# Scan layer: the softplus sum as one accumulating transfer per chunk, and ten of 32 products du*B on GpSimd

### What does this kernel compute?

```python
dt = jax.nn.softplus(dt_r @ W_dt.T + b_dt)
A = -jnp.exp(A_log)

def step(state, inp):
    dt_t, B_t, C_t, u_t = inp
    dA = jnp.exp(dt_t[:, :, None] * A)
    state = dA * state + dt_t[:, :, None] * B_t[:, None, :] * u_t[:, :, None]
    y = jnp.einsum('bin,bn->bi', state, C_t)
    return (state, y)
```

### What was edited?

The constants: GpSimd makes du*B in ten steps of 32, at other places than before, and DT_STEPS has five entries. The first of these steps issues one transfer from GpSimd that adds all four blocks of sp_e to dt, and signals 16 when it has landed; the other four make du. ScalarE and GpSimd wait for the whole transfer where they waited for single blocks. GpSimd also increments a semaphore that nothing waits for (s_passed), and two of ScalarE's semaphores become one.

```diff
-    POOLED = (2, 4, 6, 8, 10, 15, 17, 19)
+    POOLED = (1, 4, 6, 9, 12, 16, 18, 21, 23, 26)
...
-    DT_STEPS = (25, 26, 27, 28, 29, 30, 31, 31)
+    DT_STEPS = (25, 28, 29, 30, 31)
...
                     if cb == 0 and c is not None:
-                        act.wait_ge(s_dt, c * IB + IB)
+                        act.wait_ge(s_dt, c * 16 + 16)
...
                 if k % NS == 0:
-                    act.wait_ge(s_dt, c * IB + (2 if k == 0 else 4))
+                    act.wait_ge(s_dt, c * 16 + 16)
...
             def dt_step(c, par, i):
 
-                cb = i // 2
-                if i % 2 == 0:
+                if i == 0:
                     pool.wait_ge(s_softplus, c + 1)
-                    nc.gpsimd.tensor_tensor(dt[:, par, cb, :], dt[:, par, cb, :], sp_e[:, cb, :], ALU.add).then_inc(s_dt, 1)
+                    pool.sem_inc(s_passed, 1)
+                    nc.gpsimd.dma_start(dt[:, par, :, :].rearrange("p a n -> p (a n)"), sp_e[:, :, :].rearrange("p a n -> p (a n)"),
+                                        accum_op=ALU.add).then_inc(s_dt, 16)
                 else:
-                    pool.wait_ge(s_dt, c * IB + (cb + 1))
+                    cb = i - 1
+                    pool.wait_ge(s_dt, c * 16 + 16)
                     nc.gpsimd.tensor_tensor(du[:, par, cb, :], dt[:, par, cb, :], u[:, par, cb, :], ALU.mult).then_inc(s_du, 1)
```

More of the change, by code:

```diff
@@ L850, in mamba @@
         s_silu, s_parts, s_hi, s_softplus = m.sem("silu"), m.sem("parts"), m.sem("hi"), m.sem("softplus")
-        s_tail, s_keep, s_sp1 = m.sem("tail"), m.sem("keep"), m.sem("softplus_exp")
+        s_keep, s_sp1 = m.sem("keep_or_tail"), m.sem("softplus_exp")
         s_dt, s_du = m.sem("dt"), m.sem("du")
@@ L857, in mamba @@
         s_bu, s_scan, s_carry, s_hc, s_ys = m.sem("bu"), m.sem("scanned"), m.sem("carried"), m.sem("hc"), m.sem("y_added")
-        s_yev = m.sem("y_gated")
+        s_yev, s_passed = m.sem("y_gated"), m.sem("pool_passed")
         block = ctx.enter_context(nc.Block())
@@ L1146, in tail @@
                 nc.scalar.activation(hs[:, :, 0:TAPS - 1], hs[:, :, T:T + TAPS - 1], ACT.Copy,
-                                     scale=keep_now[:, pn:pn + 1]).then_inc(s_tail, 1)
-                act.wait_ge(s_tail, c + 1)
+                                     scale=keep_now[:, pn:pn + 1]).then_inc(s_keep, 1)
+                act.wait_ge(s_keep, c * 2 + 2)
             def silu_u(c, pn):
@@ L1209, in body @@
                 nc.scalar.copy(keep_now[:, 1 - p:2 - p], keep_sb[:, bass.ds(c + 1, 1)]).then_inc(s_keep, 1)
-                act.wait_ge(s_keep, c + 1)
+                act.wait_ge(s_keep, c * 2 + 1)
                 for k in range(STEPS):
```

### Where does the old version spend its time?

How to read it: one execution, slowest core, us unless ns; L and a number is a source line. 1 busy time by engine, 2 the same in 40 slices (tenths; PEclk the granted TensorE clock), 3 DMA queues, 4 the chain that set the end, 5 groups by cost and what they waited for, 6 DMA issues and landing times. The chain is left out here.

```text
span 9724.2 us, 147314 instructions
## 1 busy us (share of the span) xinstructions
PE 8604.1 (88%) x39146; PEld 5441.9 (56%) x39250; DVE 7673.2 (79%) x9029; ACT 5636.7 (58%) x10400; POOL 6769.1 (70%) x3316
## 2 busy tenths in 40 slices
PE   8999998978898898888988888888899888888778
PEld 2774676645555555555555555555555555555557
DVE  7005201249999999999999999999999999999976
ACT  1222122346667776667776677766677766777542
POOL 0000000139999999999899999999998999999820
PEclk9999999989989988999899889889888989998899
DMA  0000001433333333333333333333333333333342
GB/s 25 13 13 26 9 13 45 139 98 104 107 104 107 105 104 103 108 105 105 105 104 107 106 106 105 104 104 108 106 103 105 103 108 105 106 103 106 94 146 69
DMA packets 582826, 884.28 MB, mean 91 GB/s; under 512 B 57203, under 2 KB 242519, under 8 KB 580967
## 3 DMA queue, kind: packets, MB, share of 16 engines
q1 hardware_dynamic: 582039, 874.93, 29.4%
HBM read 778.24 MB, written 96.47 MB: 90 GB/s over the span
## 5 line engine op out<-in xcount | busy, mean ns | idle before, releaser
L1351 POOL TENSOR_TENSOR mm_hc<-mm_h,mm_c 128x1024 f32<-128x1024 f32 x2048 | 4804.6, 2361 | 539.0 <-DVE mm_h L1301 503.7
L1301 DVE TENSOR_TENSOR_SCAN mm_h<-mm_da,mm_carry,mm_p_x 128x512 f32<-128x512 f32 x3072 | 3758.3, 1266 | 0.0
L1052 PE MATMUL mm_p_y<-mm_ident,mm_hc 128*128 128x128 f32 x16384 | 2505.8, 303 | 115.3 <-POOL mm_hc L1351 62.3
L1052 PEld LDWEIGHTS mm_p_y<-mm_ident,mm_hc 128*128 128x128 f32 x16384 | 2057.0, 155 | 695.0 <-issue 559.5
L1283 DVE TENSOR_TENSOR mm_p_x<-mm_du,mm_p_b 128x512 f32<-128x512 f32 x3072 | 1950.3, 681 | 134.0 <-issue 69.9
L1185 ACT ACTIVATE mm_da<-mm_dt,mm_a 128x512 f32<-128x512 f32 x3072 | 2044.1, 715 | 12.6 <-POOL mm_dt L1332 2.6
L1294 DVE TENSOR_TENSOR_SCAN mm_h<-mm_p_x,mm_carry,mm_bu 128x512 f32<-128x512 f32 x1024 | 1253.6, 1266 | 248.7 <-POOL mm_bu L1342 145.1
L1342 POOL TENSOR_TENSOR mm_bu<-mm_du,mm_b 128x1024 f32<-128x1024 f32 x512 | 1208.5, 2360 | 1.9 <-DMA mm_b<-bc 1.7
L1173 ACT ACTIVATE mm_p_x<-mm_dt,mm_a 128x512 f32<-128x512 f32 x1024 | 703.3, 691 | 810.9 <-DVE mm_h L1301 810.8
L1033 PE MATMUL mm_p_b<-mm_parts,mm_pick 48*128 48x512 bf16 x1536 | 656.5, 427 | 526.1 <-DVE mm_p_x L1283 524.8
L1191 ACT ACTIVATE mm_carry<-mm_h,mm_keep_now 128x2 f32<-128x2 f32 x2047 | 591.0, 289 | 777.2 <-DVE mm_h L1301 626.5
(11 more groups left out here) (232 smaller groups left out, 9534.3 us busy)
## 6 DMA issues: line engine op xcount, KB each, us to landing
mm_c<-bc SPq DMA_DIRECT2D x2048, 256.0 KB, 3.2
mm_b<-bc SPq DMA_DIRECT2D x512, 256.0 KB, 3.6
xn<-fc_xn SPq DMA_DIRECT2D x256, 128.0 KB, 2.1
mm_xn<-xn SPq DMA_DIRECT2D x64, 512.0 KB, 4.5
mix<-mm_out SPq DMA_DIRECT2D x128, 256.0 KB, 3.4
co_xo<-mix SPq DMA_DIRECT2D x128, 256.0 KB, 2.8
at_xT<-in_xT SPq DMA_DIRECT2D x4, 2048.0 KB, 10.8
at_xnow<-in_x SPq DMA_DIRECT2D x16, 512.0 KB, 4.4
```

The lines of the kernel that those rows point to most:

```text
L1052: mm = nc.tensor.matmul(y_block(tb, j), hc[:, k % HB, j, tb * P:(tb + 1) * P], ident_sb[:, :], is_transpose=True, start=False, stop=(k % N ...
L1301: nc.vector.tensor_tensor_scan(h[:, k % 4, j, :], da[:, k % 4, j, :], p_x[:, j, :], carry[:, p, k, j:j + 1], ALU.mult, ALU.add).then_inc(s ...
L1351: nc.gpsimd.tensor_tensor(hc[:, k % HB, :, :], h[:, k % 4, :, :], c_sb[:, k % CRING:k % CRING + 1, :].broadcast_to([P, 2, T]), ALU.mult).t ...
```

### How long did it take before?

| | us | share of the span |
|---|---|---|
| time, median of 3 runs (9732.23 to 9750.95) | 9736.31 | |
| the profiled execution: its time | 9726.04 | |
| the profiled execution: its span | 9724.2 | |
| TensorE (PE) busy | 8604.1 | 88% |
| VectorE (DVE) busy | 7673.2 | 79% |
| ScalarE (ACT) busy | 5636.7 | 58% |
| GpSimd (POOL) busy | 6769.1 | 70% |

### Faster or slower?

The kernel now needs 1.9% more time.

The changed kernel takes 9919.85 us (median of 4 runs, 9912.79 to 9940.07) against 9738.58 us before (median of 4): ratio 1.0186, 95% interval 1.0174 to 1.0198. It is slower by 181.3 us, 2.9 us for each of 63 chunk periods. 9540 us were forecast.

What follows compares the result with a forecast made beforehand. VectorE and GpSimd were taken to share the scan layer's limit. VectorE's 104.1 us busy plus 3.9 us waits made a 108.0 us chunk, 3.1 us less, 195 us over about 63 periods: 9540 us, range 9420 to 9750.

Steps and rivals of the forecast that it cites:

- VectorE and GpSimd share the limit: Scan layer, chunk of 111.1 us: VectorE busy 106.6 us and GpSimd 102.7 us, both taken as limiting.
- The work that moves: Two of 24 products du*B leave VectorE, 2.5 us a chunk less; GpSimd gains two products, loses four adds.
- The waits: VectorE's waits in a chunk, mostly on GpSimd's product bu, fall from 4.9 to 3.9 us as products spread out.
- The transfer: Adding 1024 KB to dt lands in about 10.8 us, just in time for GpSimd's need 10.4 us after issue.
- reading the destination counts as twice the bytes: Landing estimate for the 1024 KB adding transfer: 10.8 us, against about 6.6 us for a plain one.
- The way named as the strongest to a slower end: Transfer lands only after 20 us; GpSimd idles 12.9 us, its chunk becomes 116.2 us, the time about 10,060 us.

### Why was the prediction wrong?

**The main cause.** The change makes du*B on GpSimd in ten steps of a chunk instead of eight, and three of the ten are steps 21, 23 and 26. In such a step ScalarE writes the decay into the PSUM tile that the step before has just used, so it can't do so ahead; ordinary decays are made three steps ahead. At 21 to 26 these decays stand in ScalarE's program order behind the next chunk's softplus, and VectorE waits for them 2.0, 2.5 and 4.0 us, 8.5 us in every chunk. Over 63 chunks that is 536 us. Against it stand 147 us that VectorE's fewer products save, and about 237 us of waits that went, for GpSimd's product (2.2 us a chunk) and at step 15 (1.56 us). At other steps VectorE waits for ScalarE 1.0 us a chunk, 63 us, and ahead of its own products it is idle 32 us less; in all 536 - 147 - 237 + 63 - 32 = 183 us, where 181.3 us were measured. With the sum added by the transfer, the number kept at eight and only three steps moved, from 15, 17 and 19 to 21, 23 and 26, the kernel took 10038.80 us instead of 9649.27 us. With the Exp and Ln of the softplus left out the changed kernel took 9636.10 us instead of 9919.85 us, and the wait at step 26 was gone. The waits at 21 and 23 stayed there at 2.0 and 1.9 us: the trace shows their decays behind the softplus's Relu and Abs, and at step 21 behind 1.6 us in which ScalarE itself waits for TensorE, but no run took these away.

**VectorE and GpSimd share the limit: right for the kernel before, not for the one after.** VectorE's 1000 us held 959 us of work before and 912 us after. ScalarE, busy 58% of the span, became what VectorE waits for. An engine with much spare time held another up here, where its result can be made only at the last moment.

**The work that moves: right.** The forecast took 2.5 us a chunk off VectorE; the page of the changed kernel shows 146.7/64 = 2.3 us less (busy time 7526.5 us after 7673.2). GpSimd's product is still 2.36 us.

**The waits: the step that failed.** The forecast said that VectorE's waits fall from 4.9 to 3.9 us a chunk because the products are spread over the chunk; by the traces they rose from 5.0 to 10.1 us. It counted only the wait for GpSimd, and that did fall, from 2.3 to 0.1 us a chunk on its product bu. A further wait for ScalarE at the new steps stood in it at nothing, and the wait for ScalarE's decay rose from 1.6 to 9.5 us. The forecast called the 4.9 us mostly waits for GpSimd; in the 1000 us that it was read from, 22.6 of 44.5 us are. A row of the trace before warned of the rest: 13.3 of the 35.9 us before the scans of the eight steps ended on ScalarE, 1.5 us in each of nine chunks. The trace puts nearly all of it at step 15, three steps after ScalarE's Silu block at step 12 with its two table loads. What that row asked is where ScalarE's other block lies (the softplus, with Exp, Ln and two table loads, from step 20 to right after step 24) and whether a new step of GpSimd's falls into it or close behind; three do.

**The transfer: it lands in time, as forecast, and somewhat sooner.** The estimate was 10.8 us to landing and about 1 us of GpSimd's time; measured were 8.6 us (8.3 to 9.5) and 0.87 us. Within the chunks GpSimd was never idle for it; once, ahead of the first chunk, it was, for 6.1 us. With the transfer alone, at the old eight places, the kernel took 9649.27 us, 85 us less than before. That reading the destination counts as twice the bytes is not shown: no plain transfer of 1024 KB was run, and 8.6 us lies between the 6.6 us estimated for one and the 10.8 us. The way named as the strongest to a slower end, a landing after 20 us, did not come about. The Trainium skill (DMA: Bandwidth & Descriptors, Anatomy of one DMA — SWDGE (gpsimd) path) fits a transfer issued by GpSimd as 2.0 us plus its bytes at 436 GB/s. By that an estimate for 1024 KB is 4.4 us; this adding transfer took 8.6 us, so the measurement differs and decides.

**Not the TensorE clock.** The mean granted clock fell from 0.909 to 0.898 with the change, but the slowest kernel of all, with eight steps and three of them late, had 0.910, and the changed kernel without the Exp and Ln was 283.8 us faster at 0.900.

What was not tried is ten products at places clear of both ScalarE blocks; what that would take stays open. GpSimd kept up with ten at the present places: without the Exp and Ln (9636.10 us) VectorE waited for its product 0.5 us in all between 2200 and 8800 us.

### What carries over to other kernels?

Before a result is moved to an engine or a buffer that takes away its lead time, list by step what its producer does in program order, and what that waits for in its turn, and keep such steps out of the producer's long blocks: three steps in the wrong place cost 389.5 us here with no more work on any engine. A small steady wait in the trace before (1.56 us, once a chunk, on ScalarE) is worth placing in the chunk: it shows that a step put behind such a block waits. It does not give the price of a further one, which was 2.0 to 4.0 us here. Time parts of a change apart: the transfer alone gave a ratio of 0.9911 to the kernel before and the ten steps alone 1.0181, together 1.0186.

### What did the runs show of the hardware?

A transfer within SBUF that adds 1024 KB to its destination landed in 8.6 us beside other traffic of about 106 GB/s; plain loads of 512 and 2048 KB took 4.5 and 10.8 us in the kernel before. It replaced 4 x 1.27 = 5.1 us of GpSimd's work by 0.87 us.

ScalarE's change from Exp to Ln and back cost two table loads of 1283 ns a chunk, as the changed kernel's groups from 5000 to 6000 us show (the nine loads at L1165 and half of those at L1185; the other half follow Silu):

```profile
L1185 ACT ACT_TABLE_LOAD x18 | 23.1, 1283 | 0.3
...
L1165 ACT ACT_TABLE_LOAD x9 | 11.5, 1283 | 0.2
```

The Trainium skill (ScalarE: Activation LUTs, Table sets: the hidden batching unit) has a set that holds both exp and ln, so that going from one to the other needs no second load. The trace does not agree for this kernel as it was compiled: it loads at each change. Of the two loads the one back to Exp lies in VectorE's 4.0 us wait at step 26; the one to Ln ends 1.8 us before that wait begins.
